# Token attention of a fused kernel: scores computed a second time in transposed form, the maxima as added rows of the queries, the sums from a column of ones

**Profile.** One profiled execution on the slowest core, in us unless ns is written; L12 is line 12 of the kernel. 1 busy time (PEld: TensorE's weight loads), 2 busy tenths in 40 slices (PEclk: granted clock), 3 DMA queues, 4 the chain that ended last, 5 costly groups with the idle time before them and its releaser, 6 DMA issues.

```text
span 786.3 us, 13580 instructions
## 1 busy us (share of the span) xinstructions
PE 694.3 (88%) x4371; PEld 540.9 (69%) x4371; DVE 507.1 (64%) x1160; ACT 414.9 (53%) x867; POOL 109.6 (14%) x151
## 2 busy tenths in 40 slices
PE   2998898899889867998798499669999999999997
PEld 1677677778768735774576267337788888888896
DVE  3566576666586555544565756556467877877786
ACT  1455555645565462126113245525477777878775
POOL 5102202200210310102111800360100000000000
PEclk9999999989999987999599789969989999999999
DMA  3200200200060000000000000000023111112110
GB/s 83 69 2 5 68 9 3 67 10 3 13 196 2 1 0 1 2 1 0 0 0 8 1 0 2 0 0 0 0 74 106 54 54 53 53 42 54 28 35 9
DMA packets 25586, 21.83 MB, mean 28 GB/s; under 512 B 3766, under 2 KB 19516, under 8 KB 25551
## 3 DMA queue, kind: packets, MB, share of 16 engines
q1 hardware_dynamic: 25423, 21.23, 9.2%
q0 software_dynamic: 128, 0.16, 0.1%
HBM read 19.94 MB, written 1.28 MB: 27 GB/s over the span
## 4 chain that ended last, share of the span: by engine, by line
PE 57%; issue 26%; DVE 6%; POOL 4%; ACT 3%; POOLq 2%; DVEq 2%; SPq 1%; ACTq 0%; DMA 0%
PE ps L1027 13%; PE ps L1036 12%; PE ps L597 4%; PE ps L930 4%; PE ps L959 4%; PE ps L835 3%; PE ps L852 2%; POOL ssr L580 2%; PE ps L830 2%; PE ps L818 2%; PE ps L646 2%; PE ps L871 1%; PE ps L866 1%; PE ps L608 1%; PE ps L890 1%
## 5 line engine op out<-in xcount | busy, mean ns | idle before, releaser
L1730 ACT ACTIVATE hid<-ps,vcol_f 128x512 f32<-128x512 f32 (+1 forms) x160 | 107.2, 675 | 43.4 <-PE ps L1027 43.3
L1479 DVE TENSOR_TENSOR hid_l<-hid,hid_h 128x512 fp32r<-128x512 f32 (+1 forms) x160 | 103.3, 648 | 35.9 <-ACT hid_h L1732 32.6
L1732 ACT ACTIVATE hid_h<-ps,vcol_f 128x512 fp32r<-128x512 f32 (+1 forms) x120 | 80.6, 672 | 0.0
L646 PE MATMUL ps<-v_tok,probT 128*128 128x128 f32 x512 | 70.9, 283 | 5.0 <-DVE intra L1099 4.4
L1531 ACT ACTIVATE prob<-ps,nmax 128x512 f32<-128x512 f32 x64 | 44.0, 687 | 59.2 <-DVE nmax L1087 56.9
L646 PEld LDWEIGHTS ps<-v_tok,probT 128*128 128x128 f32 x512 | 65.3, 199 | 8.3 <-issue 8.1
L1027 PE MATMUL ps<-y_h,w_h 128*128 (+2 forms) x160 | 61.4, 384 | 0.0
L1027 PE MATMUL ps<-y_l,w_h 128*128 (+2 forms) x160 | 61.2, 382 | 0.0
L1027 PE MATMUL ps<-y_h,w_l 128*128 (+2 forms) x160 | 61.1, 382 | 0.0
L1036 PE MATMUL ps<-hid_h,w_l 128*128 128x512 f32 (+1 forms) x160 | 59.6, 373 | 0.0
L1036 PE MATMUL ps<-hid_l,w_h 128*128 128x512 f32 (+1 forms) x160 | 59.6, 372 | 0.0
(11 more groups left out here) (263 smaller groups left out, 1456.7 us busy)
## 6 DMA issues: line engine op xcount, KB each, us to landing
gate_b<-gimg_d SPq DMA_DIRECT2D x32, 256.0 KB, 3.2
w<-in_L_txt_W SPq DMA_DIRECT2D x8, 256.0 KB, 2.8
w_raw<-in_L_ffn_W SPq DMA_DIRECT2D x8, 256.0 KB, 3.7
w_e<-in_L_ffn_W SPq DMA_DIRECT2D x8, 256.0 KB, 4.4
gate_b<-gtxt_d SPq DMA_DIRECT2D x8, 154.0 KB, 2.9
x_in<-in_x SPq DMA_DIRECT2D x4, 256.0 KB, 3.8
out<-seq SPq DMA_DIRECT2D x4, 256.0 KB
w_k<-in_L_txt_Wk SPq DMA_DIRECT2D x4, 64.0 KB, 1.9
```

The lines of the kernel that those rows point to most:

```text
L646: mm = pe.matmul(ps[:, BANK_O, 0:2 * CH], probT[:, n % 2, j * P:(j + 1) * P], v_tok[:, j, a // 2 * 2 * CH:(a // 2 + 1) * 2 * CH], start=(j ...
L1479: dve.tensor_tensor(hid_l[:, e % 2, f, 0:width], hid[:, n % 4, 0:width], hid_h[:, e % 2, f, 0:width].bitcast(F32), ALU.subtract).then_inc( ...
L1730: op = act.activation(hid[:, n % 4, 0:width], ps[:, n % 4, 0:width], ACT.Gelu_apprx_tanh, bias=bias)
L1732: op = act.activation(hid_h[:, e % 2, f, 0:width], ps[:, n % 4, 0:width], ACT.Gelu_apprx_tanh, bias=bias)
```

**Old kernel.**

| | before |
|---|---|
| median of three runs | 794.72 us (790.83 to 795.57) |
| profiled execution, its own time | 788.0 us |
| its span | 786.3 us, granted clock 0.935 |
| PE busy | 694.3 us (88%) |
| DVE busy | 507.1 us (64%) |
| ACT busy | 414.9 us (53%) |
| POOL busy | 109.6 us (14%) |
| first to last exponential of the first loop | starts at 24.3 and 265.7 us |

**Task.**

```python
def _attn(q, k, v, scale):
    scores = jnp.einsum('bld,bmd->blm', q, k) / scale
    w = jax.nn.softmax(scores, axis=-1)
    return jnp.einsum('blm,bmd->bld', w, v)
...
qkv_ecg_intra = _attn(proj(ecg, w1), proj(ecg, w2), proj(ecg, w3), scale)
qkv_ecg_inter = _attn(proj(ecg, w4), proj(pcg, w5), proj(pcg, w6), scale)
ecg_out = qkv_ecg_inter + alpha * qkv_ecg_intra
qkv_pcg_intra = _attn(proj(pcg, w7), proj(pcg, w8), proj(pcg, w9), scale)
qkv_pcg_inter = _attn(proj(pcg, w10), proj(ecg, w11), proj(ecg, w12), scale)
pcg_out = qkv_pcg_inter + gamma * qkv_pcg_intra
```

**Patch.** The score product of a block of queries is still computed, but only for its maximum. The negated maxima of the four blocks of a head are put, as a high part and a remainder, into a matrix of zeros (nmax_cols), and products with an identity add them to the queries as two more rows of the head (rows 24 and 25 of its 32); the keys get a one in those rows. The product of a block of keys with these shifted queries is then the transposed, shifted score, whose exponential is written straight to probT. For this the keys are held four times, each with all but one head's rows set to zero (k_strips, by GpSimd), and all 128 rows are contracted. The values have a column of ones after every head's 64, so that the 65th column of a value product is the sum. Heads are now the outer order and blocks the inner; four blocks of outputs gather in one bank and are scaled together once a head. The scores for the maxima run four units ahead into the next head or batch, and the projections of the next batch are spread over the turn before it. The scores have one bank and the transposed scores another.

```diff
-        low_sel = sb1("low_sel", [P, 2, 4])
-        low_rows = sb1("low_rows", [P, 2])
+        low_sel = sb1("low_sel", [P, 3, 4])
+        low_rows = sb1("low_rows", [P, 3])
+        strip = sb1("strip", [P, 4])
+        ident_r = sb1("ident_r", [P, P], F32R)
         q_high = sb1("q_high", [P, TOK], F32R)
         k_high = sb1("k_high", [P, TOK], F32R)
         w_tv = sb1("w_tv", [P, 4 * CH])
         xT = sb1("xT", [P, TOK])
         qT = sb1("qT", [P, TOK], F32R)
         kT = sb1("kT", [P, TOK], F32R)
-        v_tok = sb1("v_tok", [P, TT, 4 * CH])
-        prob = sb1("prob", [P, 2, TOK])
+        k_strips = sb1("k_strips", [P, 4, TOK], F32R)
+        q_shift = sb1("q_shift", [P, 2, TOK], F32R)
+        v_tok = sb1("v_tok", [P, TT, 3 * (CH + 1) + 2 * CH])
         probT = sb1("probT", [P, 2, TOK])
         nmax = sb1("nmax", [P, UNITS])
-        psum_e = sb1("psum_e", [P, UNITS])
-        rsum = sb1("rsum", [P, UNITS])
-        intra = sb1("intra", [P, 2, CH])
+        nmax_cols = sb1("nmax_cols", [P, TT, P], F32R)
+        rsum = sb1("rsum", [P, 4, TT])
+        intra = sb1("intra", [P, TT, CH])
+        inter = sb1("inter", [P, TT, CH])
...
+        BANK_S, BANK_ST, BANK_PRE, BANK_O = 0, 1, 2, 3
+        ROW_MAX = 3 * DQ
+        AT_VB, AT_X, AT_K, AT_Q, AT_QT, AT_VA = 0, 4, 6, 8, 12, 13
+        S_FIRST = {0: 0, 1: 2, 2: 3, 4: 4, 5: 6, 6: 7, 8: 8, 9: 10, 10: 11, 13: 13, 14: 15}
+        S_SECOND = {0: 1, 4: 5, 8: 9, 12: 12, 13: 14}
...
+            def key_strip(b, a, first=False):
+
+                pool.wait_ge(S["k_ready"], nth(b, 1, 1))
+                if not first:
+                    pool.wait_ge(S["turned_full"], nth(b, UNITS, 4 * a + 4 - UNITS))
+                pool.tensor_tensor(k_strips[:, a, :], kT[:, :].bitcast(F32), strip[:, a:a + 1].broadcast_to([P, TOK]), ALU.mult).then_inc(S["k_strip"], 1)
...
+            def first_loop_turn(l, last=False):
                 add_bias(pool, bo_r, l)
+                if not last:
+                    key_strip(l + 1, 0)
+                    key_strip(l + 1, 1)
                 rstd_txt(l, 2)
                 add_bias(pool, b2_r, l)
+                if not last:
+                    key_strip(l + 1, 2)
 
                 pool.wait_ge(S["e_high"], nth(l, 1, 1))
                 experts = bass.ds(2 * l, 2)
                 pool.tensor_tensor(w1_l[:, experts, :], w1_raw[:, :, :], w1_h[:, experts, :].bitcast(F32), ALU.subtract).then_inc(S["e_split"], 1)
+                if not last:
+                    key_strip(l + 1, 3)
+                rstd_txt(l, 3)
...
+            def tok_project_k(b):
                 pe.wait_ge(S["xT_ready"], nth(b, 1, 1))
-                for k, bank in enumerate((BANK_Q, BANK_K)):
-                    pe.matmul(ps[:, bank, :], w_qk[:, k, :, :].rearrange("p a r -> p (a r)"), xT[:, :], start=True, stop=True).then_inc(S["proj_full"], 1)
-
-            def tok_project_v(b):
-                pe.wait_ge(S["out_done"], nth(b, UNITS, 1))
-                for half in range(2):
-                    for t in range(2):
-                        tile_ = 2 * half + t
-                        mm = pe.matmul(ps[:, BANK_V + half, t * 256:(t + 1) * 256], xT[:, tile_ * P:(tile_ + 1) * P],
-                                       w_tv[:, :], start=True, stop=True)
-                    mm.then_inc(S["proj_full"], 1)
-
-            def tok_scores(b, n):
-                i, a = divmod(n, 4)
-                if n == 0:
-                    pe.wait_ge(S["q_ready"], nth(b, 1, 1))
-                    pe.wait_ge(S["k_ready"], nth(b, 1, 1))
-                if n >= 2:
-                    pe.wait_ge(S["prob_ready"], nth(b, UNITS, n - 1))
-                rows_ = slice(32 * a, 32 * a + 3 * DQ)
-                pe.matmul(ps[:, BANK_S + n % 2, :], qT[rows_, i * P:(i + 1) * P], kT[rows_, :], start=True, stop=True).then_inc(S["score_full"], 1)
-
-            def tok_turn(b, n):
+                pe.matmul(ps[:, BANK_PRE, :], w_qk[:, 1, :, :].rearrange("p a r -> p (a r)"), xT[:, :], start=True, stop=True).then_inc(S["proj_full"], 1)
+
+            def tok_project_q(b):
+                pe.wait_ge(S["k_ready"], nth(b, 1, 1))
+                pe.matmul(ps[:, BANK_PRE, :], w_qk[:, 0, :, :].rearrange("p a r -> p (a r)"), xT[:, :], start=True, stop=True).then_inc(S["proj_full"], 1)
+
+            def tok_project_v(b, half):
+                pe.wait_ge(S["va_ready" if half else "q_ready"], nth(b, 1, 1))
+                for j in range(TT):
+                    mm = pe.matmul(ps[:, BANK_PRE, j * P:(j + 1) * P], xT[:, j * P:(j + 1) * P],
+                                   w_tv[:, half * 2 * CH:(half + 1) * 2 * CH], start=True, stop=True)
+                mm.then_inc(S["proj_full"], 1)
+
+            def tok_scores(b, u, first=False):
+                a, i = divmod(u, 4)
+                if i == 0:
+                    pe.wait_ge(S["k_strip"], nth(b, 4, a + 1))
+                    if a == 0:
+                        pe.wait_ge(S["q_ready"], nth(b, 1, 1))
+                    if not first:
+                        pe.wait_ge(S["q_shifted"], nth(b, 4, a))
+                else:
+                    pe.wait_ge(S["max_ready"], nth(b, UNITS, u))
+                pe.matmul(ps[:, BANK_S, :], qT[:, i * P:(i + 1) * P], k_strips[:, a, :], start=True, stop=True).then_inc(S["score_full"], 1)
+
+            def tok_shift_queries(b, a):
+
+                pe.wait_ge(S["nmax_split"], nth(b, 4, a + 1))
+                pe.matmul(ps[:, BANK_S, :], ident_r[:, :], qT[:, :], start=True, stop=False, skip_group_check=True)
+                for i in range(TT):
+                    mm = pe.matmul(ps[:, BANK_S, i * P:(i + 1) * P], nmax_cols[:, i, :], ident_r[:, :],
+                                   start=False, stop=True, skip_group_check=True)
+                mm.then_inc(S["shift_full"], 1)
+
+            def tok_turned_scores(b, n):
+                a, j = divmod(n, 4)
+                if j == 0:
+                    pe.wait_ge(S["q_shifted"], nth(b, 4, a + 1))
+                if n >= 1:
+                    pe.wait_ge(S["prob_ready"], nth(b, UNITS, n))
+                pe.matmul(ps[:, BANK_ST, :], k_strips[:, a, j * P:(j + 1) * P], q_shift[:, a % 2, :], start=True, stop=True).then_inc(S["turned_full"], 1)
+
+            def tok_values(b, n):
+
+                a, j = divmod(n, 4)
                 pe.wait_ge(S["prob_ready"], nth(b, UNITS, n + 1))
+                if j == 0:
+                    pe.wait_ge(S["out_done"], nth(b, 4, a + 1))
                 if n == 0:
                     pe.wait_ge(S["va_ready"], nth(b, 1, 1))
+                if n == 4:
                     pe.wait_ge(S["vb_ready"], nth(b, 1, 1))
-                else:
-                    pe.wait_ge(S["probT_ready"], nth(b, UNITS, n))
-                for j in range(TT):
-                    mm = transpose(ps[:, BANK_T, j * P:(j + 1) * P], prob[:, n % 2, j * P:(j + 1) * P], P)
-                mm.then_inc(S["probT_full"], 1)
-
-            def tok_values(b, n):
-
-                a = n % 4
-                pe.wait_ge(S["probT_ready"], nth(b, UNITS, n + 1))
-                pe.wait_ge(S["out_done"], nth(b, UNITS, n + 1))
-                for j in range(TT):
-                    mm = pe.matmul(ps[:, BANK_O, 0:2 * CH], probT[:, n % 2, j * P:(j + 1) * P],
-                                   v_tok[:, j, a // 2 * 2 * CH:(a // 2 + 1) * 2 * CH], start=(j == 0), stop=(j == TT - 1))
-                mm.then_inc(S["out_full"], 1)
+                for i in range(TT):
+                    mm = pe.matmul(ps[:, BANK_O, i * P:(i + 1) * P], probT[:, n % 2, i * P:(i + 1) * P],
+                                   v_tok[:, j, a * (CH + 1):a * (CH + 1) + P], start=(j == 0 and i == 0), stop=(j == TT - 1), skip_group_check=True)
+                mm.then_inc(S["value_done"], 1)
...
+                def scores(u):
+                    if u is not None and u < 12:
+                        tok_scores(t, u + 4)
+                    elif u is not None and not last:
+                        tok_scores(t + 1, u - 12)
+
                 for n in range(UNITS + 2):
                     if n < UNITS:
-                        tok_scores(t, n)
+                        tok_turned_scores(t, n)
+                    if n % 4 == 3 and (n < UNITS - 1 or not last):
+                        if n < UNITS - 1:
+                            tok_shift_queries(t, n // 4 + 1)
+                        else:
+                            tok_shift_queries(t + 1, 0)
+                    scores(S_FIRST.get(n))
+                    if n == AT_VB:
+                        tok_project_v(t, 1)
...
                     if 1 <= n <= UNITS:
-                        tok_turn(t, n - 1)
-                    if n == UNITS + 1 and not last:
-                        tok_project_qk(t + 1)
-                    if n >= 2:
-                        tok_values(t, n - 2)
+                        tok_values(t, n - 1)
+                    if not last:
+                        if n == AT_X:
```

(195 more changed lines are left out.)

46 lines of the change are left out of this document (19 added, 27 removed).

**Predicted.** TensorE was taken to bound the first loop: its work grows by say 4 us a turn, waits shrink by 1, so 3 us a turn, 12 in all; 794.7 + 12 is about 807 us, range 783 to 828.

**After the run.** The edit cost 5.3% of the run time.

| | before | after |
|---|---|---|
| median | 793.62 us (790.83 to 795.57, 4 runs) | 835.67 us (831.08 to 835.99, 4 runs) |
| ratio | | 1.0534, 95% interval 1.0481 to 1.0588 |
| profiled execution, its own time | 788.0 us | 835.85 us |
| its span, granted clock | 786.3 us, 0.935 | 834.1 us, 0.911 |
| PE, DVE, ACT, POOL busy | 694.3, 507.1, 414.9, 109.6 us | 698.8, 501.0, 375.4, 126.2 us |

The kernel became slower by 42 us. ScalarE's busy time fell by 39.5 us, GpSimd's grew by 16.6, and TensorE's, the busiest engine's, grew by 4.5 us, while the span grew by 47.8 us: most of the time went into standing still of TensorE. For a turn of the loop I take the second, from one text residual at its end to the next, before and after.

A forecast was written before the change was run, and what follows sets the result against it.

The forecast's parts named there:

- the waits: TensorE's waits in the first loop, 3.7 us a turn before: forecast to shrink by 1 us a turn net.
- two such places: Steps 5 and 13 of a turn, where a maximum stands behind text work on VectorE: 1 to 1.5 us of wait each.
- bubble: Gap of 1.71 us at the first exponential of a turn: to go, since the next batch is prepared ahead.
- The wait behind the text's second normalisation in a turn: At step 13 of a turn, a score waits for a maximum queued on VectorE: 1 to 1.5 us.
- the other place: At step 5 of a turn, a score waits for a maximum queued behind text work on VectorE: 1 to 1.5 us.
- TensorE's own work: TensorE's products in the first loop: to grow by 3.0 to 4.8 us, say 4 us a turn.
- The shift: Products adding the maxima to the queries, five per head for four heads: 3.5 to 5.3 us more a turn.
- the transposed one: Added transposed score product in the first loop, as wide as the first: 16 x 0.43, or 6.9 us a turn.
- The premise: TensorE bounds the first loop, busy 56.3 of some 60 us a turn; removing waits can win only 3.7 us.
- The gelu gap: After the up product, the projection that filled TensorE during the gelus is gone: some 1.8 us open there.

**Why the prediction was wrong.**

It forecast slower, and it was, but by 12 us where 42 were measured (793.62 to 835.67 us); the time lies outside its range.

**The step that failed: the waits.** The forecast saw that each score product would wait for the maximum before it, as the scores now have one bank, and priced two such places at 1 to 1.5 us each. It then let TensorE's waits shrink by 1 us a turn on balance, without a reason: by its own terms (1.7 us of bubble gone at the start of a turn, 1.8 us opened while the gelus run, 2 to 3 us for the two places) they grow by 2.1 to 3.1 us. With these the forecast would have been 819 to 823 us, in its range but still short. In the second turn TensorE stood still for 5.4 us before and 15.3 us after, and 10.6 us of the 15.3 was the wait of score products for a maximum. Over the first loop, from the first exponential to the last text residual, it stood still for 20.1 us before and 55.9 us after. This is the main cause of the measured outcome: over the run TensorE stood still for 36.8 us ahead of score products. A score product took the one score bank, its maximum stood in VectorE's list behind text normalisation, or residual and statistics, and the next score product, with all that TensorE had queued behind it, waited for it. With the preparation of the later batches left out, which frees a bank, giving the scores two banks took the kernel from 833.8 to 811.7 us, and the wait for the maximum from 44.1 to 10.0 us. Moving only the maxima forward in VectorE's list, with one bank, took the changed kernel from 835.7 to 826.4 us; both measures together, with a scaling moved too, gave 806.2 us.

**Why the size was so far off.** The wait behind the text's second normalisation in a turn was forecast at up to 1.5 us and took 4.13, because the maximum (0.68 us) waited for a normalisation of 2.79 us that itself waited for GpSimd, and for a scaling after that; the other place forecast at 1 to 1.5 us took 1.77. The wait of 3.43 us at the seam of two turns was not seen at all: the first maximum of a turn stands behind the text residual, its statistics and the token statistics, and with one bank the next score waits for it. The bubble of 1.71 us that was to go there was replaced by one of twice its length.

**TensorE's own work: forecast to grow, and by the trace it fell.** It was to grow by about 4 us a turn. Busy time in the second turn grew by 2.0 us (57.67 to 59.64), but 14.5 us of it lay at 1.2 GHz after, against 3.4 before. Four value products take 1.91 us there and 1.06 at 2.4 GHz; with that ratio, an estimate, the turn's work at 2.4 GHz is 56 us before and 53 after. The shift was overpriced: with its products left out, the kernel took 826.5 us, 9 us less, or 2.3 us a turn where 3.5 to 5.3 had been put down. So were the score products: the transposed one was set at the 0.43 us of the old score, but the one that starts at 44.03 us held TensorE for 0.31 us, until the next started at 44.34. At 0.12 us less for 32 score products of either kind, that is some 4 us a turn, an estimate.

**The premise.** "What counts is TensorE's own work" held in part. With the shift products left out the time fell by 9 us. With the preparation of three batches left out, some 13 us of TensorE's work by estimate, it fell by 2 us only, and the second turn stayed at 75 us: there the work that went had filled time in which TensorE now waits, or runs at a lower clock (a mean of 0.82 instead of 0.89).

**The gelu gap was right.** While the gelus run TensorE was to stand still for 1.8 us a turn, and 1.6 us were measured in the second.

**Left out.** The preparation of the first batch was set at nothing. The first exponential starts 8.6 us later (32.9 against 24.3 us), as keys, queries, and four scores and maxima of the first head follow one another with nothing beside them, and VectorE's setup ends behind them. No run isolated this term. The granted clock was not in the forecast either: in the first loop 13.7 us were at 1.2 GHz before and 68.3 us after. Seven of these twelve stretches at 1.2 GHz after began during, or right at the end of, a standstill of over 3 us: TensorE did nothing from 157.06 to 161.15 us and the clock had fallen by its end, and the value products after it took 1.91 us where they take 1.06 at 2.4 GHz. Four others began with no standstill of over 1 us in the 12 us before, so the waits do not account for all of it. The Trainium skill ("TensorE: Matmul & The Clock Gate", Part 1) says that the low clock is the default and activity releases it, and the seven stretches agree. Its Terms put the penalty at the time at the low clock times the share of pulses withheld; an estimate by that for the 54.6 us more is 27 us, which is too high here, as TensorE stood still in 8.9 of the 68.3 us. From the 46 us more in which it was busy at 1.2 GHz, and the 1.91 and 1.06 us, the estimate is 21 us.

**The balance.** The two profiled executions differ by 47.8 us: 8.6 by the later start, 35.8 by TensorE's standing still in the first loop, 4.7 by its busy time there, less 1.3 in the rest of the kernel. The 4.7 are, by the same estimate, some 21 us of lower clock less some 16 us of work. How much of the lower clock would go with the waits was not isolated.

**What stays open.** The kernel with two banks and the new order, without its 13 us of preparation, still takes 806.2 us against 792.7 us of the kernel before. The later start, the shift products and 9.6 us of waits for the text's normalisation are candidates that add up to more than that; how they share it wasn't measured. Nor was a kernel with two score banks and all batches prepared, since no bank is free: the 22 us of the second bank are shown only where the later batches are not prepared.

**What to carry to other kernels.**

When an engine's results come back through another engine that works through a mixed list, price a single buffer not by the duration of its reader but by everything that stands ahead of that reader in its list, including what those pieces wait for themselves. A change that adds less than 1% to the busy time of the busiest engine can cost 5%: list, for each buffer with one copy, which instruction frees it and what is queued before that instruction. And when one such wait is taken away, look for the next single buffer behind the same blocker before counting the gain.

**What the runs showed of the hardware.**

Less work, no less time, and a lower clock: without the preparation of three batches the one-bank kernel ran its second turn in 74.95 us, at a mean clock of 0.82 instead of 0.89 (the changed kernel took 74.96 us for it). The following windows of the changed kernel show its longest kind of standstill, where a score product waits for a maximum, and the stretch after it (start and end, length, busy time (instructions) of TensorE, its weight loads, VectorE, ScalarE and GpSimd, mean granted clock, DMA share, GB/s):

```profile
157.06:161.15 4.09, 0.00 (x0) 0.00 (x0) 3.96 (x7) 0.60 (x1) 2.20 (x2) 0.79 0.00 0
161.15:166.20 5.05, 5.05 (x19) 4.25 (x19) 1.76 (x3) 0.60 (x1) 2.32 (x1) 0.50 0.00 0
```

TensorE is busy for 0.00 of 4.09 us, the clock falls within that stretch (a mean of 0.79), and the next 5.05 us, in which TensorE is busy throughout, run at 0.50, which is 1.2 GHz.

The four pieces of the text's normalisation on VectorE, from SBUF to SBUF, took 1.10 us at 111.65, where GpSimd had just ended its addition, 2.79 us at 157.06, where GpSimd had an addition and a key strip under way, and 2.05 us at 307.83, beside an addition alone:

```profile
110.16 1.27 POOL L329 TENSOR_TENSOR tx_res<-tx,bo_r 77x512 f32<-77x512 f32 x1 [0.38 <-issue]
...
111.65 1.10 DVE L1207 TENSOR_SCALAR tx_n<-tx,tx_mv,tx_rs 77x128 f32<-77x128 f32 x4
...
307.77 1.26 POOL L329 TENSOR_TENSOR tx_res<-tx,b_r 77x512 f32<-77x512 f32 x1
307.83 2.05 DVE L1207 TENSOR_SCALAR tx_n<-tx,tx_mv,tx_rs 77x128 f32<-77x128 f32 x4 [1.47 <-POOL tx_rs L521]
```

The Trainium skill ("SBUF — State Buffer", "SBUF: two separate sides") says that GpSimd and some operations of VectorE (in a two-port mode, or with two inputs from SBUF) share a pair of ports that the one that starts first holds for its whole instruction while the other is blocked. The three durations agree with it, but no run here shows which mode these operations took, or separates this from other causes.
